# The general path laid in front of the main path, and no branch hints

**Profile.** One profiled execution on the slowest core, in us unless ns is written; L12 is line 12 of the kernel. 1 busy time (PEld: TensorE's weight loads), 2 busy tenths in 40 slices (PEclk: granted clock), 3 DMA queues, 4 the chain that ended last, 5 costly groups with the idle time before them and its releaser, 6 DMA issues.

```text
span 55.4 us, 1131 instructions; the slowest of 8 cores (53.4 to 55.4 us)
## 1 busy us (share of the span) xinstructions
PE 47.6 (86%) x410; PEld 37.6 (68%) x410; DVE 37.7 (68%) x101; ACT 32.8 (59%) x65; POOL 11.4 (21%) x30
## 2 busy tenths in 40 slices
PE   2999568999999999699891999999999999696450
PEld 2999455977674675688370999888988765255430
DVE  0700799419408919946984198899999999999540
ACT  0800764021139966902592479999999999960450
POOL 4300039991000000040003999000000000000000
PEclk9999999999999999999999999999999999999999
DMA  0499999999999999999999999999999999972703
GB/s 0 90 305 186 310 304 286 256 207 90 93 80 92 86 72 80 80 90 84 96 87 90 72 84 74 99 75 87 81 91 80 94 89 79 89 60 45 257 0 95
DMA packets 3319, 6.40 MB, mean 115 GB/s; under 512 B 497, under 2 KB 1777, under 8 KB 3186
## 3 DMA queue, kind: packets, MB, share of 16 engines
q0 software_dynamic: 2160, 3.15, 70.8%
q1 hardware_dynamic: 1152, 3.18, 19.9%
q10 hardware_dynamic: 2, 0.00, 0.1%
HBM read 15.24 MB, written 0.52 MB: 284 GB/s over the span
## 4 chain that ended last, share of the span: by engine, by line
DMA 42%; PE 25%; DVE 15%; POOL 7%; ACT 5%; issue 2%; DVEq 0%; ACTq 0%
DMA f_w_linear<-wl 33%; DMA s_x_t<-x 9%; PE f_bank L322 7%; POOL f_w_linear L242 4%; PE f_bank L314 3%; PE f_bank L307 3%; PE f_bank L281 3%; PE f_bank L266 3%; ACT f_square L470 3%; DVE f_top L507 2%; DVE f_x_less L546 2%; DVE f_x L549 2%; DVE f_bn L554 2%; DVE f_xq L563 2%; POOL f_rms L253 2%
## 5 line engine op out<-in xcount | busy, mean ns | idle before, releaser
L350 PE MATMUL f_bank<-f_x_T,f_w_gating 128*128 128x256 fp8e4 (+1 forms) x160 | 14.4, 251 | 0.0
L350 PEld LDWEIGHTS f_bank<-f_x_T,f_w_gating 128*128 128x128 fp8e4 x160 | 13.0, 98 | 1.3
L380 PE MATMUL f_bank<-f_w_linear,f_acts 128*128 128x384 fp8e4 (+1 forms) x64 | 7.6, 273 | 1.6 <-DMA f_w_linear<-wl 1.6
L261 PE MATMUL f_bank<-f_idle 128*128 128x128 bf16 x84 | 7.3, 263 | 1.0 <-DVE f_idle L499 1.0
L380 PEld LDWEIGHTS f_bank<-f_w_linear,f_acts 128*128 128x128 fp8e4 x64 | 4.8, 98 | 4.4 <-DMA f_w_linear<-wl 2.5
L322 PE MATMUL f_bank<-s_W,f_h_T 128*128 128x256 f32 x32 | 7.7, 390 | 0.0
L261 PEld LDWEIGHTS f_bank<-f_idle 128*128 128x128 bf16 x84 | 6.9, 123 | 1.0 <-DVE f_idle L499 1.0
L322 PEld LDWEIGHTS f_bank<-s_W,f_h_T 128*128 128x128 f32 x32 | 5.6, 189 | 1.6 <-DVE f_h_T L539 0.5
L242 POOL DMA_DIRECT2D f_w_gating<-wg x8 | 4.4, 589 | 5.8 <-DMA s_x_t<-x 5.8
L496 DVE SCALAR_TENSOR_TENSOR f_seen<-f_w_gating,f_seen 128x512 uint32<-128x512 uint32 x8 | 5.5, 684 | 0.0
L460 ACT ACTIVATE f_gelu<-f_gate 128x512 bf16<-128x512 bf16 x8 | 5.0, 630 | 0.3
(11 more groups left out here) (94 smaller groups left out, 61.2 us busy)
## 6 DMA issues: line engine op xcount, KB each, us to landing
f_w_gating<-wg POOLq DMA_DIRECT2D x8, 256.0 KB, 17.7
s_x_t<-x SPq DMA_DIRECT2D x2, 512.0 KB, 5.7
s_W<-W SPq DMA_DIRECT2D x1, 1024.0 KB, 11.5
f_w_linear<-wl POOLq DMA_DIRECT2D x4, 192.0 KB, 14.7
s_first<-first SPq DMA_DIRECT2D x1, 546.0 KB, 8.3
out<-f_e SPq DMA_DIRECT2D x2, 192.0 KB, 2.1
f_w_linear<-wl POOLq DMA_DIRECT2D x1, 128.0 KB, 16.6
out<-f_e SPq DMA_DIRECT2D x2, 64.0 KB, 1.6
```

The costliest lines, as they stand in the source:

```text
L261: pe.matmul(free_bank[:, 0:P], idle[:, :], idle[:, :], start=True, stop=True)
L350: mm = pe.matmul(dst[j % 2][:, i * OWN + r0:i * OWN + r1], w[:, g, k, i * P:(i + 1) * P], x_T[:, k, r0:r1], start=(k == 0), stop=(k == KD ...
L380: mm = pe.matmul(y_ps[c * OT + t], acts8[:, k, t * P:(t + 1) * P], w8_linear[c][:, k, :], start=(k == 0), stop=(k == HB - 1))
```

**Timings so far.**

| | before |
|---|---|
| median of 3 runs | 56.89 us (56.41 to 57.31) |
| the profiled execution, its own time | 56.84 us |
| its span on the slowest core | 55.4 us (cores: 53.4 to 55.4) |
| TensorE busy | 47.6 us (86%) |
| VectorE busy | 37.7 us (68%) |
| ScalarE busy | 32.8 us (59%) |
| GpSimd busy | 11.4 us (21%) |
| share of w_linear transfers in the chain that ended last | 33% |
| DMA queues named "instruction" | 5 packets, 0.07 MB |

**Reference program.**

```python
x = x + _L0_xattn_ref(ctx_512, _layernorm(x), W0, a_self0, a_neigh0, b0, W1, a_self1, a_neigh1, b1)
x = x + _L0_ffn_ref(_layernorm(x), w_gating, w_linear)

def gat_layer(x, adj, W, a_self, a_neigh, b):
    feat = jnp.einsum('nf,hfo->hno', x, W)
    e = leaky_relu(attn_self[:, :, None] + attn_neigh[:, None, :], 0.2)
    e = e + MASK_VAL * (1.0 - adj)[None, :, :]          # MASK_VAL = -1e10, adj = layernorm(x)
    alpha = jax.nn.softmax(e, axis=-1)
    out = jnp.einsum('hnm,hmo->hno', alpha, feat) + b[:, None, :]
    ...
    return jax.nn.elu(out)                              # two such layers, 8 heads of 64

def _L0_ffn_ref(x, w_gating, w_linear):                 # fp8 e4m3 products, hidden size 2048
    return _qdot(gelu(_qdot(x, w_gating[0])) * _qdot(x, w_gating[1]), w_linear)
```

**Patch.** An unconditional branch to "quick" now stands at the beginning; the blocks follow in the order "redo", "quick", "done", "joined". The calls of announce, and with them all branch hints, are gone, as are the four nop instructions in "done". The arithmetic, the loads and the waits of both paths are the same. The five calls of announce stood behind SyncE's load of W1, ahead of GpSimd's wait for x, behind TensorE's 56 warm-up matmuls, behind ScalarE's load of b1, and behind VectorE's memset of seen.

```diff
@@ -984,27 +979,22 @@
         stored = sem("stored")
         flag_ready = sem("flag_ready")
         engines = (nc.sync, nc.scalar, nc.vector, nc.tensor, nc.gpsimd)
-        hints = []
-
-        def announce(engine):
-
-            hints.append((engine, engine.mark_branch_hint_location()))
-
-        fast_program(nc, T, S, sem, bad_flag, flag_ready, stored, announce)
-        for engine in engines:
-            engine.wait_ge(flag_ready, 1)
-        redo = nc.values_load(bad_flag[0:1, 0:1], min_val=0, max_val=1)
-        for engine, far in hints:
-            engine.br_cond(redo > 0, "redo", "done").branch_hint(far)
+
+        nc.br("quick")
         with nc.body("redo"):
             for engine in engines:
                 engine.wait_ge(stored, 16 * FAST_STORES)
             nc.all_engine_barrier()
             dense_program(nc, T, S, sem, stored)
             nc.br("joined")
+        with nc.body("quick"):
+            fast_program(nc, T, S, sem, bad_flag, flag_ready, stored)
+            for engine in engines:
+                engine.wait_ge(flag_ready, 1)
+            redo = nc.values_load(bad_flag[0:1, 0:1], min_val=0, max_val=1)
+            for engine in engines:
+                engine.br_cond(redo > 0, "redo", "done")
         with nc.body("done"):
-            for engine in (nc.scalar, nc.vector, nc.tensor, nc.gpsimd):
-                engine.nop()
             nc.sync.wait_ge(stored, 16 * FAST_STORES)
             nc.br("joined")
         nc.switch_bb("joined")
```

More of the change, by code:

```diff
@@ L51, with fast_program @@
 BAD = 1e30
-def fast_program(nc, T, S, sem, bad_flag, flag_ready, stored, announce):
+def fast_program(nc, T, S, sem, bad_flag, flag_ready, stored):
     with ExitStack() as st:
@@ L212, in sync_program @@
             sp.dma_start(W1[:, :, :], T["W1"]).then_inc(W1_loaded, 16)
-            announce(sp)
             for i, (t, c0, c1) in enumerate(Y_PARTS):
@@ L229, in gpsimd_program @@
             G.memset(ones_b[:, :], 1.0).then_inc(consts_set, 1)
-            announce(pool)
             pool.wait_ge(x_loaded[XPARTS - 1], 16)
@@ L289, in tensor_program @@
             keep_warm(56, bank[2])
-            announce(pe)
             pe.wait_ge(idents_ready, 2)
@@ L400, in scalar_program @@
             act.dma_start(b1[0:1, :], T["b1"]).then_inc(b1_loaded, 16)
-            announce(act)
             square_x(0)
@@ L503, in vector_program @@
             mark(V.memset(seen[:, :], 0))
-            announce(dve)
             def find_tops(t):
```

**Outcome.**

| | before | after |
|---|---|---|
| median | 56.87 us (56.35 to 57.54, 10 runs) | 66.07 us (64.86 to 67.66, 10 runs) |
| the profiled execution, its own time | 56.84 us | 64.43 us |
| its span on the slowest core | 55.4 us | 63.0 us |
| spans of the 8 cores | 53.4 to 55.4 us | 57.9 to 63.0 us |

What follows compares the result with a forecast made beforehand. The prediction took data to bound the kernel: the load of x, then 18.30 us of w_linear transfer. Adding 0.15 us at the start and 0 at the end gave about 57.05 us; forecast 57.0 us, range 56.2 to 58.5.

Steps and rivals of the forecast that it cites:

- SyncE and GpSimd jump over little: At the start: SyncE skips 23 DMA issues and a few waits, delaying the load of x by 0.1 to 0.2 us.
- TensorE and VectorE jump over hundreds of instructions: At the start: fetching far code perhaps costs 2 us; warm-up ends near 8.3 us, second turning about 1 us later.
- nothing that matters starts before: At the start: nothing important begins before the load of x, issued at 0.75 us, lands at 5.91 us.
- The wait of 1.20 us near the end absorbs that: Near the end: TensorE's 1.20 us wait for the last w_linear piece hides the second turning's delay of about 1 us.
- At the end the branch falls through: At the end: code follows directly, a quicker branch gains nothing, 0.3 us of a slower one is hidden; term 0.
- The strongest way to the other side: Load of x waits for a fetch, or unhinted branch stalls 1.5 us: near 58.3 us; slower by over 2%, chance 0.26.

**Why the prediction was wrong.**

The forecast was 57.0 us, in a range of 56.2 to 58.5; 66.07 us was measured. The main cause: behind the jump ScalarE starts late, so its 2 KB load of b1 (the bias with which TensorE opens the sums of the second layer) is issued at 3.3 to 3.9 us instead of 0.74 us. The issue then holds ScalarE for 3.7 to 6.4 us instead of 0.5 us, and b1 is there at 12 to 15 us. The composing matmuls, which merge the two one-hot gathers into one, read ScalarE's copies of the one-hot tiles and stand behind the matmuls with b1 in TensorE's order: they start at 12.9 to 15.6 us instead of 7.8 to 9.5 us, and on most cores then run at the lower clock. With that load moved to SyncE, and all else as changed, the kernel took 58.95 us: 6.8 of the 9.2 us are gone.

- "SyncE and GpSimd jump over little", so that the load of x is delayed by 0.1 to 0.2 us: right. SyncE issues x at 0.90 us instead of 0.75 us, and GpSimd's first memset of the kernel comes at 0.89 us instead of 0.74 us.
- "TensorE and VectorE jump over hundreds of instructions", 2 us, and the turning of the one-hot tiles comes 1 us later: right in kind, too small in size. VectorE's first instruction came at 3.65 to 4.70 us instead of 0.83 us, 2.8 to 3.9 us later, and TensorE's warm-up matmuls at 4.4 to 4.9 us instead of 1.00 us. The last turning matmuls start at 10.0 to 11.4 us, where 8.31 us stood and about 9.3 us was forecast. This miss alone would have been enough: with b1 loaded by SyncE in time, the kernel still took 58.95 us, 2.4 us more than before, and above the range. The Trainium skill ("Runtime: NRT & Kernel Launch", section "Instruction fetch mechanics") says that a taken branch out of the fetched window stalls until its page has come by DMA; the trace agrees, with three code packets on every core begun at 1.5 to 2.5 us in the kernel after, as many as there are late engines, where the kernel before begins its first at 11.8 to 15.0 us. No run varied the length of the block that is jumped over, so that the late start is the fetch rests on these packets.
- The step that failed: "nothing that matters starts before" x lands. The sum followed SyncE, TensorE and VectorE, and left ScalarE out. The trace of before has a 2 KB load of b1 issued by ScalarE at 0.74 us, and TensorE opens its sums with b1 before it composes, but the wait had ended long before and so stood in no row of waits. Put late alone, with seven dummy activations on ScalarE in the kernel before, that load cost 5.05 us (61.57 against 56.52 us). In the kernel after with b1 loaded by SyncE, a second 2 KB load issued by ScalarE, which TensorE does not wait for, cost 3.9 us more than without it (62.94 us, 6.33 us over its own before, where 2.43 us stood without it): that is the price of ScalarE being held.
- "The wait of 1.20 us near the end absorbs that": such slack was there, but it had the size of 1 us. From the first composing matmul to the writing of the flag, a core of after that kept its clock needs 43.1 us and the slowest core of before, which still waits for weights, 44.3 us (9.47 to 53.81 us); whatever start is later than that 1.2 us counts in full. On the slowest core the composing was late by 5.75 us; less 1.2 us of slack and with 2.8 us for the lower clock that gives 7.35 us, and the flag was late by 7.31 us (61.12 against 53.81 us); these are differences of the same times and no independent check.
- The clock was no term of the sum at all. TensorE was idle for 0.7 to 4.1 us ahead of b1; five of eight cores then got a mean clock of 0.939 to 0.973, and needed 44.7 to 45.9 us instead of 43.1 us. With 40 more warm-up matmuls in the gap the five cores that no longer waited kept 0.996 to 1.000, but the time was 65.77 us: on the slowest core b1 came only at 16.1 us.
- "At the end the branch falls through", nothing lost: right. The span ends 1.7 to 1.9 us behind the flag in the kernel after, without a hint, and 1.4 to 1.8 us behind it before. Taken from the kernel before alone, the hints cost 2.97 us (59.49 us), because there "done" lies behind "redo".
- The strongest way to the other side, 58.3 us, named the load of x waiting for a fetch, or a stalled branch of 1.5 us; it was neither. No row gave the 1.5 us; the one kernel here whose last branch had to reach far without a hint lost 2.97 us.

The parts of the 9.2 us, in the order in which the runs take them off: about 2.9 us for b1's late landing, 3.9 us for ScalarE's being held, 2.4 us for the late VectorE and TensorE. They are differences of medians from different sets of runs, each against its own before (the interval of the last one is 2.1 to 3.3 us). The clock is in the first two, and the order of removal decides how much each gets. The last 2.4 us did not shrink much with 24 warm-up matmuls instead of 56 (58.62 us): two cores then composed at half the speed.

**What to carry to other kernels.**

A block that is jumped over at the beginning is not free even when the branch is: here three of five engines started 2.6 to 3.9 us late behind it, at the moment when its first small loads should be ahead of the large ones. Before placing code, list for every engine its first instruction and who waits for what it starts; a wait that shows as zero can be the one with the least slack. If a rare path must exist, here it was cheaper behind the main path with hints (56.52 us) than in front of it even with its worst effect mended (58.95 us).

**What the runs showed of the hardware.**

- A small load issued late is served late. Issued at 0.74 us, b1's two packets moved at 1.5 to 3.5 us; issued at 4.42 us, in the old order behind the loads of x, of the block with W0 and of W1 on SyncE's queue, they moved at 8.5 to 11.5 us. The Trainium skill ("DMA: Bandwidth & Descriptors", section "Queues, rings and completion order") says that each DMA engine takes turns between the queues that have work, packet by packet. By that rule alone b1, on a queue of its own, would have been served soon after it was queued. Its packets moved only 4 to 7 us after the issue began; the trace does not show when they stood in the queue, and why they came so late is open.
- The issue of a 2 KB load can hold ScalarE for 3.4 to 7.0 us. It did so only in kernels with the jump: in the kernel before, with ScalarE made late by seven dummy activations, it took 0.5 us on all cores. The DMA view of after, core 4, from 7 to 10 us (queue, kind: packets, MB, share):

```profile
q1 hardware_dynamic: 164, 0.93, 101.6%
q14 instruction: 2, 0.02, 1.5%
```

These are a second pair of code packets, in the middle of the data. In the 8 cores of after, and in the 8 of the kernel with the second load on ScalarE, the long issue ended 1.3 to 2.1 us after one packet of this pair began (read in windows of 0.25 us). It looks as if the issue waits for the fetch of the next code; that is a pattern of 16 cores and not isolated by a run.
- The granted clock does not follow the length of the idle time alone: core 3 of after fell (0.72 in 14 to 20 us) behind a wait of 1.31 us, core 2 kept 1.00 behind one of 2.08 us. And in the kernel after with b1 from SyncE and only 24 warm-up matmuls, one core took 1.89 us for eight composing matmuls, as cores at 1.2 GHz do, while the granted clock read 1.00: there the durations show it and the clock column does not.
